# Twelve loads of a score stack issued step by step along a batch, not all at once at its start

### What does this kernel compute?

```python
# x: (4, 1024, 128); 8 heads of 16; 8 experts, each token goes to one
xn = layernorm(x)
q, k, v = (lowrank(xn, U, V, b) for each of q, k, v)      # per head 16 -> 32 -> 16, plus bias
attn = softmax(q @ k.T / 4) @ v                           # per batch and head, 1024 x 1024 scores
z = layernorm(xn) * ln_w + ln_b
e = argmax(z @ router_w);  w = sigmoid(max(z @ router_w))
routed = silu((w*z) @ gate_w[e]) * ((w*z) @ up_w[e]) @ down_w[e]
shared = silu(z @ sh_gate) * (z @ sh_up) @ sh_down
out = x + attn + (xn + routed + shared)
```

### What was edited?

Before, the stack of batch b + 2 was loaded in one go at the end of batch b, behind the last step that the sync engine follows. After, the same twelve loads are issued in batch b + 1, one behind each of the first twelve pieces that the sync engine goes through (steps 3, 6, 8, 11, 14, 16, 19, 22, 24, 27, 30 and 32); at `out` and `ht` it waits for nothing, so such a load follows the one before it at once. The first of them waits for the end of the batch before, as the first load did. This concerns the stacks of batches 2 and 3; those of batches 0 and 1 are loaded as before.

```diff
--- before.py
+++ after.py
@@ -267,14 +267,17 @@
             sp.dma_start(KS[KR:KM, :, :, :].rearrange("p a h t -> p (a h t)").rearrange("p (n m) -> p n m", m=P),
                          ONEB[:, :].unsqueeze(1).to_broadcast([NPART, 2 * H * S // P, P])).then_inc(ones_in, 16)
 
+            def load_slot(b, k, slot):
+
+                T, which = ((QS, Q_PART), (KS, K_PART))[k]
+                src = split_scr[k, which[slot], :, b * S:(b + 1) * S].rearrange("(h d) t -> d h t", h=H)
+                sp.dma_start(T[slot * DH:(slot + 1) * DH, b % 2, :, :], src).then_inc(stack_in, 16)
+
             def load_stack(b, part, parts=1):
 
-                par = b % 2
                 for slot in range(part * NSLOT // parts, (part + 1) * NSLOT // parts):
-                    rows = slice(slot * DH, (slot + 1) * DH)
-                    for k, (T, which) in enumerate(((QS, Q_PART), (KS, K_PART))):
-                        src = split_scr[k, which[slot], :, b * S:(b + 1) * S].rearrange("(h d) t -> d h t", h=H)
-                        sp.dma_start(T[rows, par, :, :], src).then_inc(stack_in, 16)
+                    for k in range(2):
+                        load_slot(b, k, slot)
 
             for c in range(NCH):
                 if c == 2:
@@ -306,6 +309,7 @@
 
             def follow(b, use, ix):
 
+                slots = list(range(N_STACK)) if b and b + 1 < B else []
                 for kind, k in use.values():
                     if kind == "gu":
                         sp.wait_ge(misc_read, misc(b, ix[kind, k] + 1))
@@ -320,6 +324,11 @@
                         for a in range(NPART):
                             sp.dma_start(QS[KR + a:KR + a + 1, par, g * HG:(g + 1) * HG, :],
                                          NMT[a * HG:(a + 1) * HG, :]).then_inc(nm_in, 16)
+                    if slots:
+                        if len(slots) == N_STACK:
+                            sp.wait_ge(pv_done, b * UPB)
+                        slot = slots.pop(0)
+                        load_slot(b + 1, slot % 2, slot // 2)
 
             sp.wait_ge(scat_out, 16 * NT)
             load_rows(None, 0)
@@ -327,9 +336,6 @@
             follow(None, PRE_USE, PRE_IX)
             for b in range(B - 1):
                 follow(b, USE[b], IX[b])
-                if b + 2 < B:
-                    sp.wait_ge(pv_done, (b + 1) * UPB)
-                    load_stack(b + 2, 0)
             follow(B - 1, USE[B - 1], IX[B - 1])
             sp.wait_ge(routed_add, 2)
             for b in range(B - 1):
```

### What did one profiled run look like?

How to read it: one execution, slowest core, us unless ns; L and a number is a source line. 1 busy time by engine, 2 the same in 40 slices (tenths; PEclk the granted TensorE clock), 3 DMA queues, 4 the chain that set the end, 5 groups by cost and what they waited for, 6 DMA issues and landing times.

```text
span 680.5 us, 10621 instructions
## 1 busy us (share of the span) xinstructions
PE 588.8 (87%) x4002; PEld 253.8 (37%) x4002; DVE 496.7 (73%) x1009; ACT 373.5 (55%) x520; POOL 129.2 (19%) x127
## 2 busy tenths in 40 slices
PE   2745646888889999999959999999599999999996
PEld 1534422344444434443414344434143434333332
DVE  6979459899967787788728777887287778888240
ACT  1545320111246667667626676676366766766896
POOL 6657222771000000000000000000000000047730
PEclk9969667899999999999969999999699999999999
DMA  5959959910000000001950000019500000011231
GB/s 126 169 172 154 184 180 173 171 52 14 11 7 17 17 15 13 19 15 35 116 69 17 15 13 17 17 33 121 67 17 14 13 17 17 15 33 42 56 95 32
DMA packets 49221, 40.40 MB, mean 59 GB/s; under 512 B 6579, under 2 KB 41907, under 8 KB 49171
## 3 DMA queue, kind: packets, MB, share of 16 engines
q1 hardware_dynamic: 47123, 35.50, 29.5%
q0 software_dynamic: 2048, 4.23, 2.4%
HBM read 23.35 MB, written 16.07 MB: 58 GB/s over the span
## 4 chain that ended last, share of the span: by engine, by line
PE 65%; DVE 14%; DMA 10%; ACT 4%; issue 3%; SPq 2%; POOL 1%; ACTq 0%; DVEq 0%
PE PS L940 18%; PE PS L786 16%; PE PS L925 14%; DVE MXP L625 6%; DMA U<-slot_x 6%; PE PS L895 5%; DMA split_scr<-U 4%; PE PS L890 3%; PE PS L858 3%; ACT U L521 2%; PE PS L900 2%; PE PS L910 1%; DVE U L706 1%; DVE U L705 1%; SPq L285 1%
## 5 line engine op out<-in xcount | busy, mean ns | idle before, releaser
L625 DVE TENSOR_REDUCE MXP<-PS 128x1 f32<-128x512 f32 x512 | 336.7, 688 | 113.9 <-PE PS L786 113.3
L521 ACT ACTIVATE U<-PS 128x1024 f32<-128x1024 f32 x256 | 252.3, 1022 | 91.4 <-PE PS L925 85.8
L786 PE MATMUL PS<-KS,QS 96*128 96x512 bf16 x512 | 197.8, 394 | 26.5 <-DVE MXP L625 20.1
L940 PE MATMUL PS<-U 128*32 128x256 f32 x2048 | 160.3, 392 | 0.4 <-ACT U L521 0.4
L925 PE MATMUL PS<-QS,KS 99*128 99x512 bf16 x512 | 152.1, 381 | 1.5 <-ACT U L521 0.9
L786 PEld LDWEIGHTS PS<-KS,QS 96*128 96x128 bf16 x512 | 49.9, 98 | 144.4 <-DVE MXP L625 91.6
L419 POOL COPY U<-VALL 128x544 f32 (+1 forms) x8 | 5.3, 668 | 433.6 <-PE PS L940 433.5
L940 PEld LDWEIGHTS PS<-U 128*32 128x32 f32 x2048 | 42.4, 108 | 79.7 <-issue 73.9
L925 PEld LDWEIGHTS PS<-QS,KS 99*128 99x128 bf16 x512 | 47.9, 99 | 62.2 <-issue 15.5
L895 PE MATMUL PS<-WGU,U 128*128 x82 | 43.7, 615 | 0.0
L502 ACT ACTIVATE U<-PS 128x256 f32<-128x256 f32 x41 | 15.7, 384 | 48.7 <-PE PS L900 48.7
(11 more groups left out here) (110 smaller groups left out, 511.1 us busy)
## 6 DMA issues: line engine op xcount, KB each, us to landing
split_scr<-U SPq DMA_DIRECT2D x16, 384.0 KB, 5.5
QS<-split_scr SPq DMA_DIRECT2D x24, 256.0 KB, 13.1
KS<-split_scr SPq DMA_DIRECT2D x24, 256.0 KB, 14.9
slot_x<-ZER SPq DMA_DIRECT2D x1, 2795.0 KB, 22.1
U<-slot_x SPq DMA_DIRECT2D x43, 65.0 KB, 1.8
slot_y<-U SPq DMA_DIRECT2D x41, 64.0 KB, 1.5
RES<-in_x_dram SPq DMA_DIRECT2D x8, 256.0 KB, 3.1
out_dram<-RES SPq DMA_DIRECT2D x3, 512.0 KB, 5.1
```

Source lines behind the costliest of these rows:

```text
L521: nc.scalar.activation(PR[:, (v % 2) * 2 + hp], PS[:, 2 * hp:2 * hp + 2, :], ACT.Exp, scale=SCALE).then_inc(p_done, 1)
L625: nc.vector.tensor_reduce(MXP[:, slot, row, j % 2:j % 2 + 1], PS[:, 4 + j % 2, :], AX.X, ALU.max).then_inc(a_max, 1)
L786: mm(PS[:, 4 + kh, :], QS[0:KR, par, head, qt * P:(qt + 1) * P], KS[0:KR, par, head, kh * CH:(kh + 1) * CH], start=True, stop=True).then_i ...
L940: last = mm(PS[j * VM:(j + 1) * VM, 6, q], VST[:, g, kt, j, :], PR[:, (u % 2) * 2 + j // 2, j % 2, q], start=(kt == 0 and part == 0), stop ...
```

### What were the times without the change?

| | before |
|---|---|
| time, median of 3 (lowest to highest) | 685.79 us (683.45 to 689.04) |
| span of the profiled execution | 680.5 us |
| TensorE matmul busy | 588.8 us (87%) |
| VectorE busy | 496.7 us (73%) |
| ScalarE busy | 373.5 us (55%) |
| DMA packets of the hardware queue | 35.50 MB, 29.5% of 16 engines |

### Faster or slower?

Change in run time: -3.0%.

| | before | after |
|---|---|---|
| time, median (lowest to highest) of 4 runs each | 685.83 us (683.45 to 689.04) | 665.43 us (664.06 to 666.43) |
| ratio of the times, 95% interval | | 0.9703 (0.9676 to 0.973) |
| span of the profiled execution | 680.5 us | 664.7 us (its time 666.43 us) |
| DMA packets of the hardware queue | 35.50 MB, 29.5% | 35.50 MB, 27.8% |
| TensorE waiting for tile rows | 14.9 us in 2 waits | none |

What follows compares the result with a forecast made beforehand. TensorE was taken to bound the kernel where the change acts; two bursts of 11.1 us (7.6 standing, some 3 slow clock) make 22 us, less 1 for remains: 685.8 - 21 = 665 us, between 660 and 671.

Steps and rivals of the forecast that it cites:

- The sum: Whole kernel: two bursts make 22 us, less 1 us, so 685.8 - 21 = 665 us.
- 11.1 us a burst: Half batches with a burst against the one without: 7.6 us of TensorE standing and some 3 of slow clock.
- The allowance of 1 us: Whole kernel: 1 us kept back from the expected gain of 22 us for what remains.
- their place in the queue: Row load issued at 330.8 us behind the burst lands only at about 349.9 us; TensorE stands for 7.6 us.
- Backlog against slack: Row loads after the change: one or two stack loads ahead, transposition 11 us later, so standing and slow clock go.
- A load's price in the drain: Stack loads ahead of a row load: each some 2.4 us, estimated from twelve taking 29 us.
- Loads too late: Rival at step 48: spread loads land later, TensorE stands some 12 us or more in both batches; about 692 us; slower 0.03.
- margin of 9 us: Last stack load goes out around 355 us, lands near 358; first score block reading the stack comes about 367 us.

### Why was the prediction right in time, and wrong in one step?

**The main cause.** Before, twelve 256 KB loads filled the DMA engines for about 29 us at the start of two batches, and a 65 KB load of a routed tile's rows, issued in the middle of it, landed after 19.1 us (18.9 in the second such batch), not 2. TensorE needed the rows 11 us after their issue and works in program order, so it stood for 7.5 us, twice (14.9 us in all), and then ran at half its clock for about 5 us, so that the next tile came 2.5 us later (10.45 us instead of 7.94 from this tile to the next). Over the first half batch with a burst that is 7.55 us of idle time and 2.67 us of slower work, together the 10.2 us by which it was longer, and twice that is the 20.4 us gained (685.83 to 665.43 us). Spread over twelve pieces of the batch, no load of rows meets more than a load or two, the rows land after 1.9 to 2.4 us, TensorE waits for none, and its clock stays at full.

**The sum.** It was taken from the lengths of half batches, 73.8 us with and 62.7 us without a burst: 11.1 us a burst, 22 in all, less 1 for remains, so 21 us and 665 us. That each half holds about the same work was right, TensorE being busy for 62.5 and 62.7 us without a burst, but a first half also has a wait of 1.06 us of TensorE for a maximum of VectorE, with which it takes 63.55 us even when all late stack loads are left out, 0.9 us more than a second half. The term should have been 10.2 us a burst. The allowance of 1 us, for another reason, made up for half of the difference, which is luck.

**The step that failed: "their place in the queue".** The prediction had the rows wait because the sync engine's queue held the burst ahead of them. With the whole burst moved to GpSimd's queue the kernel took 684.14 us, as before (ratio 1.0006, 0.9985 to 1.0027), with the rows landing after 19.4 us and TensorE standing 15.1 us in all; with the burst on ScalarE's queue the rows, issued 10 us or more after its last load, still took 12.8 and 14.2 us to land (684.06 us in one execution). What the rows wait for is the backlog in the DMA engines that all queues share: work that was issued earlier, from whatever queue, is largely done first. The forecast survived because spreading the loads shrinks the backlog and shortens the queue alike; a change that only moved the burst to an idle queue would have been forecast to gain 20 us and gained nothing.

**Backlog against slack.** The prediction had the change work because little stands ahead of a row load and 11 us remain until the rows are needed. That was borne out by doses: twelve at once stood TensorE 7.5 us a burst, ten 4.8 us (4.6 with the other two issued 8 us later, in one execution), and two bursts of six nothing. Behind six the rows landed after 6.0 and 9.0 us, and the kernel took 662.53 us, the gain of the change (ratio 0.9692 against 0.9703). It takes no fine spacing. A load's price in the drain was over-sized: 2.4 us was estimated from the drain of twelve, and taking away two of the loads ahead brought the rows 1.8 to 3.6 us forward, 0.9 to 1.8 us each.

**Loads too late.** The danger named was that single loads, too slow to fill the engines, would miss step 48 of the batch. A single load did take longer than its share of the drain, 4.3 to 7.0 us to land in the first such batch, but the last went out 35 us into the batch, as forecast, and TensorE did not wait for a stack. That last load took 5.7 us where the forecast had 3, so its margin of 9 us was closer to 6, an estimate from the 5.7 us.

**What stays open.** Why the DMA engines gave the other queue no packet for some ten microseconds (387 packets of GpSimd's queue from 329 to 340 us and none of the sync engine's) and then took turns one to one is not shown. Nor is how much the loads issued behind the rows add: with two right behind them the rows took 15.5 and 17.1 us, with these two 8 us later 15.6 and 16.5 us, but in that run, too, about 0.5 MB of what was issued later had been moved when the rows landed.

### What carries over to other kernels?

When a small load comes late, look at what was issued to all DMA engines before it, not only at its own queue: another queue gave no way past a burst here. Compare the backlog in microseconds at the time of issue with the time until the data are needed, and cut large preloads into pieces that keep the first below the second; here two halves were as good as twelve pieces. When reading a price off stretches with and without an event, check that the two stretches hold the same work and the same other waits: here one wait of 1.06 us made the price 11.1 us instead of 10.2.

### What the hardware did that had not been expected

With the burst on GpSimd's queue, the sync engine's queue had work from 329.1 us but no packet of it was served before 340 us; from 340 to 350 us the engines served 333 of its packets and 331 of the burst. With the burst on ScalarE's queue, a store issued at 334.9 us met the same: up to 345 us no packet of the sync engine's queue was served (packets, MB, share of 16 engines, from 334.9 to 345 us):

```profile
q10 hardware_dynamic: 636, 1.16, 107.2%
```

So on either queue the sync engine's new work waited 10 to 11 us for its first packet, while 1.16 to 1.26 MB of the burst went by. Standings of TensorE of 4.0 and 5.6 us for rows, and one of 4.4 us for ScalarE, were followed by a granted clock of 0.50 (1.2 GHz of 2.4), just as the 7.6 us before, while in the half batch whose only wait was the 1.07 us for VectorE it stayed at 1.00.
